# Attention and a blocked convolution on one core: the spread of the row maximum and of the row sum over the partitions

## The chip, the core and the metric

The kernel runs on one core of a Trainium2 chip. The metric is the device time of one execution in microseconds (us). The core's engines work side by side, each through its own queue of instructions in order: TensorE (PE, with its weight loads as PEld), VectorE (DVE), ScalarE (ACT), GpSimd (POOL) and SyncE (SP), which issues the transfers. An instruction waits at the head of its engine's queue until the semaphores that it names have reached their values, and all that stands behind it in that queue waits too.

## The reference

```python
# x: (4, 512, 64, 64) float32; n = h*w = 4096 pixels, CI = 128
q = wq @ xf + bq;  k = wk @ xf + bk;  v = wv @ xf + bv      # (b, 128, n)
attn = softmax(einsum('bci,bcj->bij', q, k), axis=-1)       # (b, n, n)
out = einsum('bcj,bij->bci', v, attn)
x = wo @ out + bo + xf                                      # layer 0
# layer 1: four blocks of 128 channels, each with its own 128x128 matrix
out = einsum('bhwij,ijk->bhwik', x.reshape(4 blocks of 128 channels), wc)
return gelu(x + out)                                        # exact gelu
```

For every one of the 4096 pixels of an image (a query) the kernel needs 4096 scores, their maximum, the exponentials of the scores less the maximum, the sum of these, and their product with the values.

## The kernel before, in words

The work is staged as 4 images of 8 chunks; a chunk is 512 queries against all 4096 keys of its image. Scores are kept with the keys on the 128 partitions and the 512 queries as columns, 32 blocks of 128 keys taken in 16 pairs. Products that need float precision and speed are split: each operand is a high and a low part (names ending in `_hi` and `_lo`), and three matmuls take the place of one (`split_product`, lines 324 to 326).

Because keys lie on partitions, the maximum over keys has two steps. VectorE takes the running maximum over the 32 blocks, element by element, into `max_sb` (128x512, line 780). What is left is a maximum across the 128 partitions for each of the 512 queries: TensorE transposes `max_sb` in four blocks (`max_transpose`, line 383), VectorE reduces each block along its free axis into a column per block, `max_col` (128x4, line 819), and multiplies the identity by the columns, which gives four diagonal blocks, `max_diag` (128x512, line 813). TensorE multiplies a matrix of ones with it (`max_broadcast`, line 388): now every partition of `max_ps` holds the maximum of all 512 queries. ScalarE copies that to `max_all` (line 573), GpSimd subtracts it from the scores in `s_sb` (lines 676 and 679), ScalarE takes exponentials (lines 560, 566, 569), and TensorE multiplies them with the values into `pv_ps` (lines 375 and 324 to 326; `values`).

The sum goes the same way without a transpose: VectorE adds the exponentials over the 32 blocks into `sum_sb` (128x512, the last addition, `total`, at line 808), and one matmul with ones (`sum_broadcast`, line 395) adds across partitions and spreads in one go. VectorE takes the reciprocal of 128x512 out of `sum_ps` (line 826, into `rsum_all`) and multiplies `pv_ps` by it (line 829); this quotient, called `a`, is split by ScalarE and GpSimd (`split_a`), and the second layer, `second_layer`, multiplies it with `woM`, adds the image's own data `x_raw` times `M_sb`, and ScalarE applies the gelu (line 578) and SyncE stores it.

The kernel is a pipeline over chunks. While the values of chunk g are made, the scores of chunk g+1 are made pair by pair between them, and GpSimd, ScalarE and VectorE work on both. Each engine has a fixed order, written out by hand in its own section, with the same shape: `chunk` (16 pairs) and, behind it, `between`, the boundary between two chunks. In `between` TensorE runs the second layer of chunk g-1 in four pieces, the transposes of the maximum before the fourth, then the spread of the maximum of chunk g+1 and the spread of the sum of chunk g. The values of a chunk's last pair stand before `between`, or, in the chunks that have a second layer, a chunk ahead and queries to project (`late`), behind it.

In each image the first chunk has no second layer before it, chunks 1 to 5 are the middle chunks, a loop, and have everything; chunk 6 projects no queries; chunk 7 has no chunk ahead, makes keys and values of the next image beside its own values (`keys_values`, from data that SyncE loads into `s_sb`, line 221), and is followed by `first_scores`, the 16 pairs of scores for the next image's first chunk with no values between them. The first image is preceded by a setup with its own `first_scores`. A boundary that spreads a maximum thus comes once in the setup and 7 times in each image, one in each image's chunk 7 spreads a sum alone, and `first_scores` of a later image spreads a maximum alone.

The names that matter below: `max_ps` and `sum_ps` are two banks of 128x512 in the accumulator memory; `s_ps` is the double buffer of the scores, copied to `s_sb` by ScalarE (line 546); the scores of pair p wait for the copy of pair p-2.

## Time and profile before

| | before |
|---|---|
| median of 3 runs | 2269.79 us (2267.95 to 2270.68) |
| span of the profiled execution | 2268.4 us, 30578 instructions |
| TensorE matmuls (PE) | 2149.1 us busy, 95%, 8364 |
| TensorE weight loads (PEld) | 1491.6 us, 66%, 8364 |
| VectorE (DVE) | 1927.7 us, 85%, 2898 |
| ScalarE (ACT) | 1696.2 us, 75%, 2669 |
| GpSimd (POOL) | 1413.6 us, 62%, 695 |
| transfers | 132.50 MB, mean 58 GB/s |

The busy time of an engine is that of its instructions, overlaps counted once; shares are of the span. The durations come from one execution under the profiler, and its span of 2268.4 us is the time that they add up to. Matmuls are pipelined: the time between two starts is the turn of a matmul in the queue, and its own duration is longer than that.

### The profile page before, as it was taken

What the parts mean: (1) busy time and instruction counts of PE and PEld (TensorE: products, weight loads), DVE (VectorE), ACT (ScalarE), POOL (GpSimd) and SP (SyncE); (2) the same over time, 40 slices, a digit from 0 to 9 for tenths busy, and PEclk for the clock granted to TensorE, in tenths of its full rate; (3) what the DMA queues carried; (4) which work ended last, traced back from release to release, by engine and by line L of the source; (5) the groups of instructions that cost most, each with busy time, mean ns of one, the idle gap of its engine ahead of it and who ended that gap; (6) DMA issues with size and microseconds to landing.
All of it is one profiled execution on the core that took longest, in us unless ns stands there. A gap on an engine that the chain in (4) does not pass through costs nothing.

```text
span 2268.4 us, 30578 instructions
## 1 busy us (share of the span) xinstructions
PE 2149.1 (95%) x8364; PEld 1491.6 (66%) x8364; DVE 1927.7 (85%) x2898; ACT 1696.2 (75%) x2669; POOL 1413.6 (62%) x695
## 2 busy tenths in 40 slices
PE   7999999998999999999899999999989999999996
PEld 6766666665766666666576666666667666666653
DVE  4589999998769999999867999999986889999994
ACT  3478888886567888888557788888855878888874
POOL 0077777774236777776605677777660767777764
PEclk9999999999999999999899999999989999999998
DMA  4100111113220111111322011111032101111111
GB/s 153 56 19 20 55 55 46 46 56 111 76 94 20 41 52 40 52 55 38 112 78 91 20 56 55 55 55 42 34 114 90 56 19 56 55 55 55 56 38 56
DMA packets 68065, 132.50 MB, mean 58 GB/s; under 512 B 3072, under 2 KB 4096, under 8 KB 67968
## 3 DMA queue, kind: packets, MB, share of 16 engines
q1 hardware_dynamic: 67968, 131.35, 17.3%
q8 instruction: 44, 0.72, 0.1%
q14 instruction: 53, 0.43, 0.1%
HBM read 97.78 MB, written 33.55 MB: 58 GB/s over the span
## 4 chain that ended last, share of the span: by engine, by line
PE 73%; POOL 13%; issue 6%; DVE 4%; ACT 3%; DMA 1%; DVEq 0%; SPq 0%; ACTq 0%; POOLq 0%
PE pv_ps L375 14%; PE s_ps L324 12%; PE s_ps L326 11%; PE s_ps L325 11%; POOL s_sb L679 9%; PE s_ps L351 5%; PE s_ps L402 4%; PE pv_ps L324 4%; PE pv_ps L325 4%; PE pv_ps L326 4%; POOL s_sb L676 3%; PE max_ps L388 2%; DVE max_ps L780 1%; ACT s_sb L546 1%; DVE xs_lo L735 1%
## 5 line engine op out<-in xcount | busy, mean ns | idle before, releaser
L679 POOL TENSOR_TENSOR s_sb<-s_sb,max_all 128x1024 f32<-128x1024 f32 x480 | 1158.2, 2443 | 0.0
L780 DVE TENSOR_TENSOR max_ps<-s_sb,max_ps 128x512 f32<-128x512 f32 x928 | 636.1, 685 | 7.9 <-ACT s_sb L546 0.6
L375 PE MATMUL pv_ps<-p_nat,v_nat 128*128 128x512 f32 x1024 | 530.2, 599 | 25.3 <-DVE rsum_all L829 23.3
L546 ACT ACTIVATE s_sb<-s_ps 128x1024 f32<-128x1024 f32 x512 | 519.6, 1015 | 28.2 <-PE s_ps L326 25.7
L324 PE MATMUL s_ps<-q_hi,k_lo 128*128 128x512 f32 x1024 | 407.9, 398 | 14.3 <-ACT s_sb L546 7.2
L324 PE MATMUL pv_ps<-p_hi,v_lo 128*128 128x512 f32 x512 | 404.9, 791 | 9.6 <-DVE p_lo L795 9.3
L326 PE MATMUL s_ps<-q_hi,k_hi 128*128 128x512 f32 x1024 | 405.5, 396 | 0.0
L325 PE MATMUL s_ps<-q_lo,k_hi 128*128 128x512 f32 x1024 | 404.3, 395 | 0.0
L795 DVE TENSOR_TENSOR p_lo<-p_ps,p_hi 128x512 fp32r<-128x512 f32 x512 | 348.7, 681 | 52.9 <-ACT p_ps L569 48.9
L560 ACT ACTIVATE p_nat<-s_sb 128x512 f32<-128x512 f32 x512 | 320.1, 625 | 93.0 <-POOL s_sb L679 85.5
L676 POOL TENSOR_TENSOR s_sb<-s_sb,max_all 128x512 f32<-128x512 f32 x64 | 80.6, 1281 | 486.1 <-ACT max_all L573 486.1
L569 ACT ACTIVATE p_ps<-s_sb 128x512 f32<-128x512 f32 x512 | 304.9, 596 | 79.7 <-DVE sum_sb L803 79.7
L566 ACT ACTIVATE p_hi<-s_sb 128x512 fp32r<-128x512 f32 x512 | 319.0, 623 | 18.5 <-POOL s_sb L676 18.5
L803 DVE TENSOR_TENSOR sum_sb<-p_ps,sum_sb 128x512 f32<-128x512 f32 x480 | 325.5, 678 | 0.0
L789 DVE TENSOR_TENSOR sum_ps<-p_nat,sum_ps 128x512 f32<-128x512 f32 x448 | 305.5, 682 | 3.4 <-ACT p_nat L560 1.1
L375 PEld LDWEIGHTS pv_ps<-p_nat,v_nat 128*128 128x128 f32 x1024 | 191.1, 190 | 88.5 <-issue 27.1
L324 PEld LDWEIGHTS s_ps<-q_hi,k_lo 128*128 128x128 f32 x1024 | 193.8, 189 | 82.6 <-ACT s_sb L546 25.7
L325 PEld LDWEIGHTS s_ps<-q_lo,k_hi 128*128 128x128 f32 x1024 | 193.1, 189 | 44.8 <-issue 1.8
L326 PEld LDWEIGHTS s_ps<-q_hi,k_hi 128*128 128x128 f32 x1024 | 193.4, 189 | 41.9
L325 PE MATMUL pv_ps<-p_lo,v_hi 128*128 128x512 f32 x512 | 203.9, 398 | 0.0
L326 PE MATMUL pv_ps<-p_hi,v_hi 128*128 128x512 f32 x512 | 203.5, 397 | 0.0
L666 POOL TENSOR_TENSOR a_lo<-rsum_all,a_hi 128x512 fp32r<-128x512 f32 x32 | 41.2, 1288 | 259.4 <-ACT a_hi L583 259.4
(75 smaller groups left out, 2674.8 us busy)
## 6 DMA issues: line engine op xcount, KB each, us to landing
x_raw<-in_x_dram SPq DMA_DIRECT2D x60, 1024.0 KB, 5.5
s_sb<-in_x_dram SPq DMA_DIRECT2D x32, 1024.0 KB, 5.6
out_dram<-x_raw SPq DMA_DIRECT2D x32, 1024.0 KB, 4.2
s_sb<-in_L_conv_wq_dram SPq DMA_DIRECT2D x1, 256.0 KB, 2.7
s_sb<-in_L_conv_wk_dram SPq DMA_DIRECT2D x1, 256.0 KB, 3.1
s_sb<-in_L_conv_wv_dram SPq DMA_DIRECT2D x1, 256.0 KB, 4.6
s_sb<-in_L_conv_wo_dram SPq DMA_DIRECT2D x1, 256.0 KB, 6.8
M_sb<-in_L_conv_wc_dram SPq DMA_DIRECT2D x1, 256.0 KB, 6.7
```

What stands on the lines that cost most here:

```text
L324: pe.matmul(o, a_lo, b_hi, start=start, stop=False, **more)
L325: pe.matmul(o, a_hi, b_lo, start=False, stop=False, **more)
L326: return pe.matmul(o, a_hi, b_hi, start=False, stop=stop, **more)
L375: pe.matmul(pv_ps[:, :], v_nat[:, p, :], p_nat[:, r, :], start=(p == 0), stop=False)
L546: act.activation(s_sb[:, p, :, :], s_ps[:, p % 2, :, :], ACT.Copy).then_inc(s_saved, 1)
L560: act.activation(p_nat[:, p % RING, :], s_sb[:, p, 0, :], ACT.Exp).then_inc(expn_done, 1)
L566: act.activation(p_hi[:, p % RING, :], s_sb[:, p, 1, :], ACT.Exp)
L679: pool.tensor_tensor(s_sb[:, p, :, :], s_sb[:, p, :, :], max_all[:, None, :].broadcast_to([P, 2, QC]), ALU.subtract)\
L780: dve.tensor_tensor(to[:, :], s_sb[:, p, h, :], before, ALU.max).then_inc(max_done, 1)
L789: dve.tensor_tensor(sum_ps[:, :], tile, sum_ps[:, :], ALU.add).then_inc(sum_done, 1)
L795: dve.tensor_tensor(p_lo[:, p % RING, :], p_ps[:, :], p_hi[:, p % RING, :].bitcast(fp32), ALU.subtract).then_inc(p_lo_done, 1)
L803: dve.tensor_tensor(sum_sb[:, :], p_ps[:, :], before, ALU.add).then_inc(sum2_done, 1)
```

## The change

The sum of a chunk no longer goes through one matmul with ones. TensorE takes the four blocks of `sum_sb` as stationary operands and a single column of ones as the moving one (`sum_columns`): the sums of 512 queries come out as 128x4, queries on partitions. VectorE inverts this small tile into `rsum_col`. Then the inverses are spread over all partitions by four matmuls (`broadcast_column`): the stationary operand is one column repeated 128 times, the moving one the identity, and each gives 128 columns of `sum_ps`. ScalarE copies that into `rsum_all`, behind its copy of the maximum, and VectorE multiplies as before. The maximum is spread in the same way from `max_col`, so VectorE makes no diagonal any more. `ones` shrinks to one column, and `max_diag` is gone.

```diff
-        ones = sb("ones", [P, P])
+        ones = sb("ones", [P, 1])
...
-        max_diag = sb("max_diag", [P, PT, P])
+        rsum_col = sb("rsum_col", [P, PT])
...
@@ -384,16 +385,27 @@
                 mm.then_inc(maxt_ready, 1)
 
             def max_broadcast(g):
-                pe.wait_ge(maxdiag_done, g + 1)
-                pe.matmul(max_ps[:, :], ones[:, :], max_diag[:, :, :].rearrange("p k j -> p (k j)"),
-                          start=True, stop=True)\
-                  .then_inc(maxb_ready, 1)
+                pe.wait_ge(maxcol_done, g + 1)
+                broadcast_column(max_ps, max_col).then_inc(maxb_ready, 1)
+
+            def broadcast_column(to, column):
+
+                for k in range(PT):
+                    mm = pe.matmul(to[:, k * P:(k + 1) * P], column[:, k:k + 1].broadcast_to([P, P]),
+                                   ident[:, :], start=True, stop=True)
+                return mm
+
+            def sum_columns(g):
+
+                pe.wait_ge(total_done, g + 1)
+                for k in range(PT):
+                    mm = pe.matmul(sum_ps[:, k:k + 1], sum_sb[:, k * P:(k + 1) * P], ones[:, :],
+                                   start=True, stop=True)
+                mm.then_inc(sumc_ready, 1)
 
             def sum_broadcast(g):
-
-                pe.wait_ge(total_done, g + 1)
-                pe.matmul(sum_ps[:, :], ones[:, :], sum_sb[:, :], start=True, stop=True)\
-                  .then_inc(sumb_ready, 1)
+                pe.wait_ge(rcol_done, g + 1)
+                broadcast_column(sum_ps, rsum_col).then_inc(sumb_ready, 1)
 
             def second_layer(c, g):
                 if g is not None:
@@ -418,6 +430,8 @@
                 if maximum is not None:
                     max_transpose(maximum)
                 second_layer(3, y)
+                if total is not None:
+                    sum_columns(total)
                 if maximum is not None:
                     max_broadcast(maximum)
 
@@ -582,13 +596,20 @@
                 act.wait_ge(a_done, START + g + 1)
                 act.activation(a_hi[:, :], rsum_all[:, :], ACT.Copy).then_inc(a_hi_done, 1)
 
-            def between(y, maximum):
+            def sum_broadcast(g):
+                act.wait_ge(sumb_ready, g + 1)
+                act.activation(rsum_all[:, :], sum_ps[:, :], ACT.Copy).then_inc(rsum_saved, 1)
+
+            def between(y, maximum, total):
                 second_layer(0, y)
                 second_layer(1, y)
                 second_layer(2, y)
                 second_layer(3, y)
                 if maximum is not None:
                     max_broadcast(maximum)
+                if total is not None:
+                    act.wait_ge(a_lo_done, START + total)
+                    sum_broadcast(total)
 
             def chunk(m, g, ahead, project, renew, y):
 
@@ -611,7 +632,7 @@
                     for t in RENEWED_LAST:
                         renew_step(t, renew, g + 1 + t)
                     renew_step(CHUNKS, renew, g + 1 + CHUNKS)
-                between(g - 1 if y else None, g + 1 if ahead else None)
+                between(g - 1 if y else None, g + 1 if ahead else None, g)
 
             def first_scores(m, g0, y):
                 for p in range(PAIRS):
@@ -621,7 +642,7 @@
                     if SPLIT_AT <= p < SPLIT_AT + CT:
                         split_x(p - SPLIT_AT, m + 1)
                 queries(g0 + 1)
-                between(y, g0)
+                between(y, g0, None)
 
             def image(b, last):
                 g0 = b * CHUNKS
@@ -635,7 +656,7 @@
                     first_scores(m0 + CHUNKS - 1, g0 + CHUNKS, g0 + CHUNKS - 1)
                 else:
                     split_a(g0 + CHUNKS - 1)
-                    between(g0 + CHUNKS - 1, None)
+                    between(g0 + CHUNKS - 1, None, None)
 
             act.wait_ge(b_loaded, 16 * 3)
             for t in range(CHUNKS):
@@ -808,23 +829,14 @@
                 dve.tensor_tensor(sum_sb[:, :], sum_ps[:, :], sum_sb[:, :], ALU.add)\
                    .then_inc(total_done, 1)
 
-            def to_diagonal(column, diag, done):
-
-                dve.tensor_tensor(diag[:, :, :], ident[:, None, :].broadcast_to([P, PT, P]),
-                                  column[:, :, None].broadcast_to([P, PT, P]), ALU.mult)\
-                   .then_inc(done, 1)
-
             def max_columns(g):
                 dve.wait_ge(maxt_ready, g + 1)
                 dve.tensor_reduce(max_col[:, :], max_t, AX.X, ALU.max).then_inc(maxcol_done, 1)
-                dve.wait_ge(maxcol_done, g + 1)
-                to_diagonal(max_col, max_diag, maxdiag_done)
 
             def normalise(g):
-                dve.wait_ge(sumb_ready, g + 1)
-                dve.wait_ge(a_lo_done, START + g)
-                dve.reciprocal(rsum_all[:, :], sum_ps[:, :]).then_inc(rsum_done, 1)
-                dve.wait_ge(rsum_done, g + 1)
+                dve.wait_ge(sumc_ready, g + 1)
+                dve.reciprocal(rsum_col[:, :], sum_ps[:, 0:PT]).then_inc(rcol_done, 1)
+                dve.wait_ge(rsum_saved, g + 1)
                 dve.wait_ge(pv_done, START + PAIRS * (g + 1))
                 dve.tensor_tensor(rsum_all[:, :], pv_ps[:, :], rsum_all[:, :], ALU.mult)\
                    .then_inc(a_done, 1)
```

The order on TensorE at the end of a middle chunk, before: L383 are the transposes of the maximum, L402 and L324 to L326 the second layer's fourth piece, L388 and L395 the two spreads, L375 the values of the last pair.

```order
L383 MATMUL max_ps<-ident,max_sb 128x128 [waits max_done]
L383 MATMUL max_ps<-ident,max_sb 128x128 x3
L402 MATMUL s_ps<-x_raw,M_sb 128x512
L324 MATMUL s_ps<-a_hi,woM_lo 128x512
L325 MATMUL s_ps<-a_lo,woM_hi 128x512
L326 MATMUL s_ps<-a_hi,woM_hi 128x512
L388 MATMUL max_ps<-max_diag,ones 128x512 [waits maxdiag_done]
L395 MATMUL sum_ps<-sum_sb,ones 128x512 [waits total_done]
L374 REGISTER_ALU
L375 MATMUL pv_ps<-p_nat,v_nat 128x512 [waits expn_done]
```

The same place after the change, where L402 are the sums, L394 both spreads and L414 the first matmul of the second layer's piece:

```order
L384 MATMUL max_ps<-ident,max_sb 128x128 [waits max_done]
L384 MATMUL max_ps<-ident,max_sb 128x128 x3
L414 MATMUL s_ps<-x_raw,M_sb 128x512
L325 MATMUL s_ps<-a_hi,woM_lo 128x512
L326 MATMUL s_ps<-a_lo,woM_hi 128x512
L327 MATMUL s_ps<-a_hi,woM_hi 128x512
L402 MATMUL sum_ps<-ones,sum_sb 128x1 [waits total_done]
L402 MATMUL sum_ps<-ones,sum_sb 128x1 x3
L394 MATMUL max_ps<-ident,max_col 128x128 [waits maxcol_done]
L394 MATMUL max_ps<-ident,max_col 128x128 x3
L394 MATMUL sum_ps<-ident,rsum_col 128x128 [waits rcol_done]
L394 MATMUL sum_ps<-ident,rsum_col 128x128 x3
```

Two matmuls have become twelve. The four sums have moved ahead of the maximum's spread; the spread of the inverses waits for VectorE and stands ahead of the last pair's values.

On ScalarE, before, at the boundary behind an image's chunk 6: the last gelu (L578), the copy of the maximum (L573), and then the exponentials of the next chunk.

```order
L578 ACTIVATE x_raw<-s_ps,y_bias 128x512 [waits y_ready]
L572 REGISTER_ALU
L573 ACTIVATE max_all<-max_ps 128x512 [waits maxb_ready]
L560 ACT_TABLE_LOAD
L560 ACTIVATE p_nat<-s_sb 128x512 [waits first_sub_done]
L566 ACTIVATE p_hi<-s_sb 128x512 [waits sub_done]
L569 ACTIVATE p_ps<-s_sb 128x512
```

After the change, at the same boundary:

```order
L592 ACTIVATE x_raw<-s_ps,y_bias 128x512 [waits y_ready]
L586 REGISTER_ALU
L587 ACTIVATE max_all<-max_ps 128x512 [waits maxb_ready]
L601 ACTIVATE rsum_all<-sum_ps 128x512 [waits sumb_ready,a_lo_done]
L574 ACT_TABLE_LOAD
L574 ACTIVATE p_nat<-s_sb 128x512 [waits first_sub_done]
L580 ACTIVATE p_hi<-s_sb 128x512 [waits sub_done]
L583 ACTIVATE p_ps<-s_sb 128x512
```

The copy of the spread inverses has come between the copy of the maximum and the load of the exponential's table. On VectorE the diagonal (L813) is gone, the reciprocal of 128x512 (L826) has become one of 128x4, and it still stands between the reduction of the maximum and the quotient.

## Rows read from the trace of the kernel before

**Rows 1.** Windows: stretch, length, busy PE PEld DVE ACT POOL, PEclk, DMA, GB/s

```profile
231.33:290.65 59.32, 59.04 (x217) 40.02 (x216) 54.71 (x84) 49.69 (x77) 44.64 (x22) 1.00 0.16 53
633.24:666.42 33.18, 32.90 (x134) 23.62 (x134) 27.64 (x36) 21.77 (x26) 6.36 (x5) 1.00 0.28 96
725.80:729.20 3.40, 2.88 (x5) 1.33 (x5) 0.46 (x1) 0.75 (x2) 0.10 (x1) 0.50 0.02 5
```

**Rows 2.** TensorE's timeline, end of a middle chunk: start, us, line, what [idle before, releaser]

```profile
229.82 0.40 PE L326 MATMUL s_ps<-a_hi,woM_hi 128*128 128x512 f32 x1
230.16 1.12 PE L388 MATMUL max_ps<-max_diag,ones 128*128 128x512 f32 x2
231.13 1.02 PE L395 MATMUL sum_ps<-sum_sb,ones 128*128 128x512 f32 x2
231.98 0.59 PE L375 MATMUL pv_ps<-p_nat,v_nat 128*128 128x512 f32 x1
...
236.04 0.39 PE L326 MATMUL s_ps<-q_hi,k_hi 128*128 128x512 f32 x1
236.49 1.12 PE L375 MATMUL pv_ps<-p_nat,v_nat 128*128 128x512 f32 x2
...
238.52 0.51 PE L324 MATMUL s_ps<-q_hi,k_lo 128*128 128x512 f32 x1 [0.22 <-ACT s_sb L546]
```

**Rows 3.** ScalarE's timeline, the same place

```profile
231.33 0.60 ACT L573 ACTIVATE max_all<-max_ps 128x512 f32<-128x512 f32 x1 [0.38 <-PE max_ps L388]
231.94 1.28 ACT L560 ACT_TABLE_LOAD   x1
233.31 0.63 ACT L560 ACTIVATE p_nat<-s_sb 128x512 f32<-128x512 f32 x1
...
236.92 0.63 ACT L560 ACTIVATE p_nat<-s_sb 128x512 f32<-128x512 f32 x1 [1.24 <-POOL s_sb L679]
237.46 1.01 ACT L546 ACTIVATE s_sb<-s_ps 128x1024 f32<-128x1024 f32 x1
```

**Rows 4.** Chain that ended last: start, us, engine, line, count

```profile
553.87 3.57 PE s_ps L351 x32
```

**Rows 5.** Timeline of all engines in the setup, the bias products of one column

```profile
56.09 0.28 PE L315 MATMUL max_ps<-bv_c,woM_lo 128*128 128x1 f32 x2
...
58.47 0.36 PE L319 MATMUL max_ps<-bo_c,M_sb 128*128 128x1 f32 x2
58.66 0.19 PEld L324 LDWEIGHTS s_ps<-xs_hi,wT_lo 128*128 128x128 f32 x1
...
58.87 0.16 DVE L725 COPY y_bias<-max_ps 128x4 f32<-128x4 f32 x1 [1.39 <-PE max_ps L319]
```

**Rows 6.** Groups by line, VectorE: busy us, mean ns; idle before

```profile
L826 DVE RECIPROCAL rsum_all<-sum_ps 128x512 f32<-128x512 f32 x32 | 107.4, 3357 | 93.6 <-PE sum_ps L395 93.6
```

**Rows 7.** Timeline of all engines, the boundary into an image's last chunk

```profile
531.62 2.07 PE L375 MATMUL pv_ps<-p_nat,v_nat 128*128 128x512 f32 x2 [4.26 <-DVE rsum_all L829]
...
533.86 5.03 SPq L221 DMA_DIRECT2D s_sb<-in_x_dram  x2
...
541.96 0.50 PE L324 MATMUL s_ps<-xs_hi,wT_lo 128*128 128x512 f32 x1 [1.83 <-DVE xs_lo L735]
```

**Rows 8.** Timeline of all engines, the second image's first boundary

```profile
724.15 0.66 PE L383 MATMUL max_ps<-ident,max_sb 128*128 128x128 f32 x4 [2.06 <-DVE max_sb L780]
...
725.57 0.69 DVE L813 TENSOR_TENSOR max_diag<-ident,max_col 128x512 f32<-128x512 f32 x1
...
726.32 2.08 PE L388 MATMUL max_ps<-max_diag,ones 128*128 128x512 f32 x2 [1.51 <-DVE max_diag L813]
...
728.43 0.60 ACT L573 ACTIVATE max_all<-max_ps 128x512 f32<-128x512 f32 x1 [7.17 <-PE max_ps L388]
```

**Rows 9.** TensorE's timeline, from an image's last second layer to the next's scores

```profile
632.30 1.02 PE L395 MATMUL sum_ps<-sum_sb,ones 128*128 128x512 f32 x2
633.24 0.50 PE L324 MATMUL s_ps<-q_hi,k_lo 128*128 128x512 f32 x1
```

More of the change, by code:

```diff
@@ L162, in attention_conv_kernel @@
         maxcol_done = sem("maxcol_done")
-        maxdiag_done = sem("maxdiag_done")
         maxb_ready = sem("maxb_ready")
@@ L175, in attention_conv_kernel @@
         total_done = sem("total_done")
+        sumc_ready = sem("sumc_ready")
+        rcol_done = sem("rcol_done")
         sumb_ready = sem("sumb_ready")
-        rsum_done = sem("rsum_done")
+        rsum_saved = sem("rsum_saved")
         a_done = sem("a_done")
```

## The prediction

> **What bounds the kernel now.** I read four views in this order. First the table of windows [rows 1]: a middle chunk lasts 59.32 us and TensorE is busy for 59.04 of it; the stretch in which an image's scores are first made is 33.18 us with 32.90 busy, VectorE 27.64. So TensorE's own queue sets the pace there, and what the change adds to that queue counts unless it fills a wait. Second, TensorE's timeline at the end of a middle chunk [rows 2], to find the few waits that are left. Third, ScalarE's timeline there [rows 3], to see who ends them. Fourth, TensorE's timeline where an image begins, ends and hands over, one place at a time below.
>
> In rows 2 the reader should see that the last second-layer matmul starts at 229.82 and is done with the queue by 230.06 (a pass of that kind takes its turn in 0.23 to 0.24), that the maximum is spread at 230.16 (0.1 us of waiting for the diagonal), the sum at 231.13, and the last values of the chunk start at 231.98. Two short waits follow: before 236.49 (0.2 us, for the quotient `a`: the pass of 236.04 ends its turn at 236.27) and before 238.52, the third pair of scores, released by ScalarE's copy. Nothing else waits until the next boundary. Rows 3 show the chain behind that last wait: ScalarE copies the maximum at 231.33, GpSimd subtracts it, ScalarE's second exponential starts at 236.92 only when GpSimd is done, then the copy at 237.46, then the scores at 238.52. From the copy of the maximum to those scores it is 7.19 us, none of which the change shortens. So at this boundary the moment that counts is when `max_ps` holds the spread maximum.
>
> **The price of the new operations.** A float matmul of 128x128 is two passes in the trace. 32 such passes took 3.57 us [rows 4], 0.112 each, so a column spread over four blocks is 8 x 0.112 = 0.89 us, against 2 passes of 0.43 (231.13 to 231.98) for one spread before. For the new sums of 128x1 the trace has a nearest kin: 24 passes with one moving column start between 56.09 and 58.58 (the second of the last pair, 58.47 and one step) [rows 5], 23 steps of 0.108; the four blocks are 0.87 us. They are as dear as 128 columns, because each brings its own stationary block. A reader starts 0.29 us after the last of such short passes: VectorE's copy at 58.87 behind the pass of 58.58 [rows 5]; I take 0.3. The reciprocal of 128x512 takes 3357 ns [rows 6]; of 128x4 the trace has none, but the copy at 58.87 has that shape and took 0.16 us [rows 5]; with 4/512 of the long one that is 0.16 to 0.19. The ScalarE copy of the sum is one like the copy of the maximum, 0.60 us.
>
> The Trainium skill (TensorE: Matmul & The Clock Gate, Back-to-back issue gap) gives matmuls of up to 64 columns an issue floor of about 25 ns. By it the eight passes would be 0.2 us, not 0.87; rows 5 show 0.108 apiece when every pass has its own weights, so I keep the row, and make the cheap case a rival.
>
> **A middle boundary, 20 of them (five per image).** The sums stand ahead of the maximum in TensorE's queue. 230.06 + 0.87 = 230.93: the maximum's spread starts (no wait: the diagonal that it waited for before 230.16 is gone, and its column was there earlier). Its last pass starts at 231.71, ScalarE copies at 232.01 in place of 231.33: +0.68. The sum's spread ends at 232.71 (+0.73). The third scores then start 7.19 after the copy, at 239.20. TensorE by itself would get there at 232.71 + 4.29 (last values and two pairs of scores, 231.98 to 236.27) + 1.6 (the next pair's values: 0.85 and three turns of 0.24) = 238.6. So the chain decides and the boundary costs 0.68; had TensorE decided, 0.1. The gain at 236.49 is covered by the later wait. Bounds: 0.1 below (TensorE's pace), and above, with the sums' weight loads of 0.19 us [rows 5] one after another and none beside a matmul, 0.68 + 8 x 0.08 = 1.3; I take the value of the row that has these very passes. In ScalarE's queue the new copy waits for the sum's spread (ready 232.9, done 233.5) and delays the table load (1.28 us) and the first exponential to 234.9 instead of 233.31; behind it stand two more exponentials (0.54 each), free at 236.5, still ahead of GpSimd's release, which moves to 237.6. That is the cover: 1.1 us; without it the boundary would cost what exceeds it. The product `a` waits for the copy and the last values and is done at 235.2, earlier than before. 20 x 0.68 = 13.6.
>
> The Trainium skill (ScalarE: Activation LUTs, What ACT_TABLE_LOAD costs) puts a table switch at 2.66 us with its drain. Rows 3 show 1.28 and the exponential 0.08 us later at most. By the page the queue would be free at 237.9, 0.3 past GpSimd's release; this is the rival on the table load below.
>
> **Into the last chunk of an image, 4.** TensorE waits 4.26 us for the quotient before 531.62 [rows 7], and that wait goes. But next it waits for the new image's data at 541.96 (1.83 us idle), and that load is issued at 533.86, after the second exponentials, the same chain from the maximum. It starts 0.68 later; the returned wait is spent waiting for it. 4 x 0.68 = 2.7. Were the wait really returned, the first exponential (after copy, copy, load and 0.6 for itself) would still hold the values until 530.6, a gain of 1.0.
>
> **First boundary of an image, 4.** There is no second layer to cover the maximum: TensorE idles 1.51 us for the diagonal before 726.32 [rows 8], and waits for the quotient later. The diagonal's 0.73 us (0.69 and a start of 0.04) goes, and the sums fit in what is left: the transposes from 724.15 end near 724.7, the sums at 725.6, and the spread starts there, 726.32 less 0.73. With the granted clock at 1.00 (2.4 GHz) its last pass starts at 726.4 and ScalarE copies at 726.7, against 728.43: 1.7 earlier. Before, TensorE had idled 2.06 and 1.51 us, the clock stood at 0.50 (1.2 GHz) from 725.80 to 729.20 [rows 1], and the two passes took 2.08 us. If that level stays, a pass is 0.21 and the copy 0.9 earlier. The quotient is no longer late; the chain of 7.2 is, and the third scores come earlier by the same 0.9 to 1.7. I take 1.4, near the middle, since the sums fill part of the idling but not its first 2 us: -5.6. The very first image opens alike, without the sums: -1.0, an estimate from the same rows.
>
> **Into a new image's scores, 3.** No maximum is spread here, so the three steps of the sum stand in a row on a full queue. Sums from 632.30 [rows 9]; their last pass at 633.06; the reciprocal 0.29 later (58.47 plus one pass to 58.87 in rows 5), 0.16 long, 0.05 to TensorE: 633.56; spread 0.89: scores at 634.45 in place of 633.24, +1.2. VectorE's 4 us less is worth nothing here: it is idle for 5.5 of this stretch and TensorE for 0.3 [rows 1]. 3 x 1.2 = 3.6. At the end of the last image the store and load behind the sum hide it: 0.
>
> **Sum.** 13.6 + 2.7 - 5.6 - 1.0 + 3.6 = 13.3 us, on the profiled span of 2268.4: 2281.7. The timed median, 2269.79, is 1.4 above that span; so 2283.
>
> **Rivals.**
> - *One-column matmuls are nearly free.* In rows 5 the last pair of passes spans 0.36 us, a step of 0.11 and 0.25 for the second; the first pair spans 0.28, so its step was 0.03. If every pass cost 0.03, the sums are 0.24 and the middle boundary costs 0.06, the start of an image's scores 0.6: 1.2 + 0.2 + 1.8 - 5.6 - 1.0 = -3.4, 2266: not slower. It decides if the sums take under about 0.3 us. Against it: 24 passes in 2.6 us.
> - *TensorE, not the maximum's chain, sets the third scores.* Then a middle boundary costs 0.1: 2 + 2.7 + 3.6 - 6.6 = +1.7, 2271.5. For it: the idle time there is short. Against it: the row names ScalarE as releaser.
> - *A column repeated 128 times loads slowly.* No row shows such a stationary operand. At the 0.19 us of one weight load unoverlapped, a spread is 1.52 in place of 0.89, a middle boundary 1.31, the start of an image's scores 1.8, a first boundary -0.8: 24 x 1.31 + 3 x 1.8 - 4 x 0.8 - 0.4 = +33, 2303.
> - *The table load becomes the end* (it takes 2.66): 24 x 0.3 more than forecast, 2290.
>
> **Chances.** Forecast 0.70, free sums 0.09, TensorE's pace 0.09, slow columns 0.06, table load 0.06. The forecast alone spans 2277 to 2289 (the first boundaries at 0.9 or 1.7, and 1 or 2 us an image by where the clock falls after waits like those of rows 7 and 8). The range goes to 2270 below, for the second rival and part of the first, and to 2291 above. 0.2% is 4.5 us, about what a measurement of this kernel can tell from no change. Under 2265.3 lies a part of the first rival, 0.06; between, the rest of it and the second, 0.16; slower 0.78.
>
> **What would show it.** In the changed profile: the eight one-column passes take 0.87 us and lie between the last second-layer matmul and the maximum; the copy of the maximum starts 1.95 us after that matmul's turn ends (now 1.27); the third scores follow the copy by 7.2; the middle chunk is near 60.0 us; the wait for `a` is gone everywhere, and in the last chunk the first load is 0.7 us later. It is wrong if the middle chunk is not longer, if the first boundary gains more than 2 us, or if the exponentials follow the table load and not GpSimd.

## The result: 0.52% slower, and where the time stands in the profile after

The changed kernel takes 2281.53 us (median of 4 runs, 2280.04 to 2285.03) against 2269.76 (4 runs, 2267.95 to 2270.68): a ratio of 1.0052, interval 1.0038 to 1.0066. The forecast was 2283, and slower. The profiled execution has a span of 2278.9 us against 2268.4, 10.5 more; the prediction's sum was 13.3.

The page's head, with the engines' busy time, shows that the change does to each engine what it says:

```profile
span 2278.9 us, 31864 instructions
PE 2167.9 (95%) x9004; PEld 1553.8 (68%) x9004; DVE 1807.7 (79%) x2866; ACT 1710.9 (75%) x2701; POOL 1413.8 (62%) x695
```

VectorE has lost 120 us of work and the kernel has become longer: VectorE was not what it waited for. TensorE has 640 more passes and 18.8 us more of busy time.

A middle chunk, from one copy of the maximum to the next, in the windows (stretch, length, busy us of PE, PEld, DVE, ACT and POOL, clock, DMA share, GB/s):

```profile
228.45:288.44 59.99, 59.52 (x238) 42.09 (x237) 50.93 (x83) 50.17 (x78) 44.63 (x22) 1.00 0.16 53
```

It was 59.32 [rows 1]. TensorE is busy for 59.52 of it, so it now stands idle for about 0.5 us where it had 0.3. TensorE's timeline at the end of a middle chunk answers to rows 2:

```profile
226.24 0.40 PE L327 MATMUL s_ps<-a_hi,woM_hi 128*128 128x512 f32 x1
226.47 0.95 PE L402 MATMUL sum_ps<-ones,sum_sb 128*128 128x1 f32 x8
227.28 1.14 PE L394 MATMUL max_ps<-ident,max_col 128*128 128x128 f32 x8
228.25 1.06 PE L394 MATMUL sum_ps<-ident,rsum_col 128*128 128x128 f32 x8
229.15 1.02 PE L376 MATMUL pv_ps<-p_nat,v_nat 128*128 128x512 f32 x2
...
233.23 0.39 PE L327 MATMUL s_ps<-q_hi,k_hi 128*128 128x512 f32 x1
233.46 1.02 PE L376 MATMUL pv_ps<-p_nat,v_nat 128*128 128x512 f32 x2
...
235.65 0.50 PE L325 MATMUL s_ps<-q_hi,k_lo 128*128 128x512 f32 x1 [0.47 <-ACT s_sb L560]
```

The reader is to see three things. The eight one-column passes hold the queue from 226.47 until the maximum's spread at 227.28, 0.81 us. The wait for the quotient before the second pair's values is gone: they start at 233.46, one turn of 0.23 behind the pass of 233.23, where in rows 2 they started at 236.49, 0.45 behind the pass of 236.04. And the wait before the third scores, released by ScalarE's copy, has grown from 0.22 to 0.47: that is where the returned time is lost again. ScalarE's timeline there answers to rows 3:

```profile
228.45 0.60 ACT L587 ACTIVATE max_all<-max_ps 128x512 f32<-128x512 f32 x1 [1.10 <-PE max_ps L394]
229.41 0.60 ACT L601 ACTIVATE rsum_all<-sum_ps 128x512 f32<-128x512 f32 x1 [0.36 <-PE sum_ps L394]
230.02 1.28 ACT L574 ACT_TABLE_LOAD   x1
231.32 0.63 ACT L574 ACTIVATE p_nat<-s_sb 128x512 f32<-128x512 f32 x1
...
234.05 0.63 ACT L574 ACTIVATE p_nat<-s_sb 128x512 f32<-128x512 f32 x1 [1.09 <-POOL s_sb L700]
234.59 1.01 ACT L560 ACTIVATE s_sb<-s_ps 128x1024 f32<-128x1024 f32 x1
```

From the copy of the maximum to the third scores it is 235.65 - 228.45 = 7.20 us, as before (7.19). The copy itself comes 228.45 - 226.47 = 1.98 us after the last second-layer pass has had its turn (1.27 before). The second exponential still waits for GpSimd, 1.09 us, in spite of the new copy ahead of the table load.

At the boundary into an image's last chunk (TensorE and SyncE, answering to rows 7) the long wait for the quotient has gone, a wait for the first exponential stands in its place, and the wait for the next image's data is as it was:

```profile
530.79 1.10 PE L376 MATMUL pv_ps<-p_nat,v_nat 128*128 128x512 f32 x2 [2.78 <-ACT p_nat L574]
534.48 0.37 SPq L222 DMA_DIRECT2D s_sb<-in_x_dram  x1
542.58 0.63 PE L325 MATMUL s_ps<-xs_hi,wT_lo 128*128 128x512 f32 x1 [1.86 <-DVE xs_lo L756]
```

The second image's first boundary (TensorE and ScalarE, answering to rows 8): the sums fit between the transposes and the reduced column, the spread follows without a wait for a diagonal, and ScalarE copies 3.00 us after the transposes where it took 4.28.

```profile
724.91 0.66 PE L384 MATMUL max_ps<-ident,max_sb 128*128 128x128 f32 x4 [2.06 <-DVE max_sb L801]
725.52 1.05 PE L402 MATMUL sum_ps<-ones,sum_sb 128*128 128x1 f32 x8
726.43 1.45 PE L394 MATMUL max_ps<-ident,max_col 128*128 128x128 f32 x8
...
727.91 0.60 ACT L587 ACTIVATE max_all<-max_ps 128x512 f32<-128x512 f32 x1 [5.89 <-PE max_ps L394]
```

From an image's last second layer to the next image's scores (TensorE, answering to rows 9), the three steps stand in a row and TensorE waits for the reciprocal; sums to scores is 2.13 us where one spread took 0.94:

```profile
632.08 0.95 PE L402 MATMUL sum_ps<-ones,sum_sb 128*128 128x1 f32 x8
633.30 1.16 PE L394 MATMUL sum_ps<-ident,rsum_col 128*128 128x128 f32 x8 [0.28 <-DVE rsum_col L838]
634.21 0.48 PE L325 MATMUL s_ps<-q_hi,k_lo 128*128 128x512 f32 x1
```

Laid out by the starts of the 32 copies of the maximum, the 10.5 us are: the 24 steps that end at a middle boundary or at the one into the last chunk, +0.64 to +0.73 each, together +16.6; the four steps that end at a first boundary, -1.08, -1.28, -1.44 and -1.92, together -5.7 (the first of them begins at the setup's copy); the setup, -2.4; the three steps from an image's last copy to the next image's first, +0.14, +0.30 and +0.44, together +0.9; the end, +1.2.

### The profile page after: what moved, and what is told of

Same layout as the page of the kernel before. It is cut to its first block, busy times and chain, and to the rows that moved or that the text cites. A ratio compares the mean times of both kernels' runs of the same rounds, so it can differ in the third digit from the quotient of the medians.

```text
span 2278.9 us, 31864 instructions
## 1 busy us (share of the span) xinstructions
PE 2167.9 (95%) x9004; PEld 1553.8 (68%) x9004; DVE 1807.7 (79%) x2866; ACT 1710.9 (75%) x2701; POOL 1413.8 (62%) x695
## 4 chain that ended last, share of the span: by engine, by line
PE 72%; POOL 14%; issue 6%; ACT 3%; DVE 3%; DMA 1%; ACTq 0%; SPq 0%; DVEq 0%; POOLq 0%
PE pv_ps L376 14%; PE s_ps L325 12%; PE s_ps L327 11%; PE s_ps L326 11%; POOL s_sb L700 10%; PE s_ps L352 5%; PE s_ps L414 4%; PE pv_ps L325 4%; PE pv_ps L326 4%; PE pv_ps L327 4%; POOL s_sb L697 3%; PE max_ps L394 1%; ACT s_sb L560 1%; DVE max_ps L801 1%; PE sum_ps L402 1%
## 5 line engine op out<-in xcount | busy, mean ns | idle before, releaser
L325 PE MATMUL pv_ps<-p_hi,v_lo 128*128 128x512 f32 x512 | 398.7, 779 | 17.6 <-DVE p_lo L816 17.3
L326 PE MATMUL s_ps<-q_lo,k_hi 128*128 128x512 f32 x1024 | 403.9, 394 | 0.0
L326 PEld LDWEIGHTS s_ps<-q_lo,k_hi 128*128 128x128 f32 x1024 | 193.4, 189 | 43.2
L325 PEld LDWEIGHTS pv_ps<-p_hi,v_lo 128*128 128x128 f32 x512 | 96.6, 189 | 163.7 <-issue 101.5
L326 PE MATMUL pv_ps<-p_lo,v_hi 128*128 128x512 f32 x512 | 203.8, 398 | 0.0
```

Source lines behind the costliest of these rows:

```text
L325: pe.matmul(o, a_lo, b_hi, start=start, stop=False, **more)
L326: pe.matmul(o, a_hi, b_lo, start=False, stop=False, **more)
```

## Experiments

Four theories could make a middle boundary cost 0.69 us. Mine: the maximum's spread comes later by the sums ahead of it, and the chain behind its copy is what the third scores wait for. Rivals: ScalarE's new copy delays the exponentials; TensorE's added turns cost it by themselves; the spread from a repeated column is what is slow. The timed runs of the kernel before in these sessions have medians of 2269.9, 2270.1 and 2270.3 us. After each expectation stands the middle chunk in the windows, with the columns as above.

### The sums behind the maximum's spread

```diff
-                if total is not None:
-                    sum_columns(total)
                 if maximum is not None:
                     max_broadcast(maximum)
+                if total is not None:
+                    sum_columns(total)
                 if total is not None:
                     sum_broadcast(total)
```

> The changed kernel, with the four sums moved from ahead of the maximum's spread to behind it on TensorE; nothing else. Theory (the moment at which the maximum is spread sets the third scores, until TensorE's own queue is later): at a middle boundary ScalarE copies the maximum 0.69 us earlier than in the changed kernel, but TensorE now stands idle some 0.35 us for the reciprocal between the sums and the spread of the inverses, so its queue reaches the third scores at +0.45 and decides: the middle chunk goes from 59.99 to about 59.8, the boundary into the last chunk gains the whole 0.69, the median is about 2275 us. Rival one (ScalarE's extra copy ahead of the exponentials is what costs the 0.69): that copy comes 0.45 us later still, middle chunk 60.0 to 60.4, median 2281 to 2292. Rival two (the added turns on TensorE cost it, whatever waits for the maximum): the turns stay and an idle 0.35 is added, middle chunk 60.3, median 2290.

Measured: 2280.29 us, ratio to the kernel before 1.0050 (1.0038 to 1.0062).

```profile
230.79:290.50 59.71, 59.44 (x238) 42.24 (x237) 50.29 (x83) 50.09 (x78) 44.60 (x22) 1.00 0.16 53
```

The middle chunk did what the theory said (59.71, 59.8 expected), and neither rival allows a shorter one. The total did not: 2280, not 2275. The boundaries into the last chunk gained 0.27 us each, as a middle one, and not the whole 0.69. And the steps from the first boundaries to the next copy lost 2.6 together: they grew by 1.10 in three images and fell by 0.74 in the third. ScalarE's timeline at the second image's first boundary shows what stands there; first this run, then the changed kernel:

```profile
728.92 0.60 ACT L587 ACTIVATE max_all<-max_ps 128x512 f32<-128x512 f32 x1 [5.65 <-PE max_ps L394]
732.84 0.60 ACT L601 ACTIVATE rsum_all<-sum_ps 128x512 f32<-128x512 f32 x1 [3.31 <-PE sum_ps L394]
733.45 1.28 ACT L574 ACT_TABLE_LOAD   x1
734.75 0.63 ACT L574 ACTIVATE p_nat<-s_sb 128x512 f32<-128x512 f32 x1
```

```profile
727.91 0.60 ACT L587 ACTIVATE max_all<-max_ps 128x512 f32<-128x512 f32 x1 [5.89 <-PE max_ps L394]
729.68 0.60 ACT L601 ACTIVATE rsum_all<-sum_ps 128x512 f32<-128x512 f32 x1 [1.17 <-PE sum_ps L394]
730.30 1.28 ACT L574 ACT_TABLE_LOAD   x1
731.59 0.64 ACT L574 ACTIVATE p_nat<-s_sb 128x512 f32<-128x512 f32 x1
```

ScalarE waits at its copy of the inverses for 3.31 us, and the table load and the first exponential wait behind it: 5.83 us from the maximum's copy to the first exponential, against 3.68. But the third image, where the step did not grow, has the same order. What differs is the granted clock. In the two us behind the copy, the second image (first row) makes 8 passes at 0.50 and the third 16 at 1.00:

```profile
728.92:730.92 2.00, 1.73 (x8) 1.64 (x9) 0.18 (x1) 0.60 (x1) 1.32 (x2) 0.50 0.00 0
1288.21:1290.21 2.00, 1.73 (x16) 1.64 (x15) 0.18 (x1) 0.60 (x1) 1.32 (x2) 1.00 0.00 0
```

So the lower clock decides whether the gain is lost there, and the expectation had overlooked it. Whether ScalarE's late copy or TensorE's own slow passes hold up the rest of the step is not shown by this run; the next one moves ScalarE's copy behind the first exponential.

### Further, the spread of the inverses behind the last values, and ScalarE's copy later

```diff
                 if maximum is not None:
                     max_broadcast(maximum)
                 if total is not None:
                     sum_columns(total)
+                if late:
+                    values(LAST, total)
                 if total is not None:
                     sum_broadcast(total)
-                if late:
-                    values(LAST, total)
```

and on ScalarE

```diff
-                if total is not None:
+                if total is not None and maximum is None:
                     act.wait_ge(a_lo_done, START + total)
                     sum_broadcast(total)
...
                     exp_whole(p, g)
+                    if p == 0 and y:
+                        act.wait_ge(a_lo_done, START + g - 1)
+                        sum_broadcast(g - 1)
```

> As the run with the sums behind the maximum's spread, and further: the spread of the inverses stands behind the values of the chunk's last pair, where these come in the boundary, so that they cover the reciprocal; ScalarE copies the inverses behind the first exponential of the next chunk instead of ahead of it. Theory: the maximum is copied 0.69 us earlier than in the changed kernel and TensorE has no idle time, so both the chain and the queue reach the third scores about 0.6 us earlier: middle chunk 59.4, median 2267, about the time of the kernel before. Rival one (ScalarE's copy): the copy no longer delays the exponentials, the same 59.3. Rival two (TensorE's added turns): the turns are all there, middle chunk 60.0, median 2281.

Measured: 2271.48 us, ratio 1.0007 (0.9998 to 1.0016).

```profile
228.11:287.41 59.30, 59.30 (x238) 42.17 (x237) 50.83 (x83) 50.16 (x79) 44.61 (x22) 1.00 0.16 53
```

The middle chunk is 59.30: the whole 0.69 has come back, with the same twelve matmuls as the changed kernel. That sinks the rival of TensorE's added turns. TensorE is now busy for all of it, so nothing more is to be had there by order alone. The total is 4 us above the expectation. In the profile the steps behind the first boundaries of the second to fourth image stand out: 60.93, 60.72 and 60.93 us, 4.7 more than three middle ones. There the passes run near half the clock: it is 0.50 in the first row below and 0.62 in the second, both of the second image, and TensorE is not idle in the second. The third row is the first image's place of the second row; its clock is 1.00, TensorE has time to spare, and its step is 59.08:

```profile
726.16:728.50 2.34, 2.07 (x10) 1.98 (x11) 0.18 (x1) 2.25 (x3) 1.66 (x2) 0.50 0.00 0
728.50:733.50 5.00, 5.00 (x19) 4.20 (x19) 2.48 (x4) 3.46 (x7) 5.00 (x3) 0.62 0.00 0
171.37:176.37 5.00, 4.31 (x18) 2.89 (x17) 2.85 (x5) 3.62 (x7) 5.00 (x3) 1.00 0.00 0
```

In the run before, with ScalarE's copy ahead of the exponentials, the second image's step was 61.08. So moving ScalarE's copy gave 0.15 us at most there, and the rest is TensorE's own lateness at the lower clock: the rival of ScalarE's copy does not explain the loss at this place either.

### ScalarE's copy later, and nothing else

The changed kernel with the second diff of the run before, on ScalarE, and without the first: TensorE's order is untouched.

> The changed kernel, with ScalarE's copy of the inverses moved behind the first exponential of the next chunk in the boundaries that spread a maximum; TensorE's order untouched. Theory: at a middle boundary the copy and the table load were covered (the second exponential waits 1.1 us for GpSimd), so the middle chunk stays at 59.99 and the first boundaries stay within 0.3: 2281 us, 2277 to 2284. Rival (ScalarE's copy is what costs): middle chunk 59.3, 2265.

Measured: 2282.72 us, ratio 1.0054 (1.0040 to 1.0067).

```profile
231.09:291.07 59.98, 59.52 (x238) 42.09 (x237) 50.91 (x83) 50.19 (x79) 44.63 (x22) 1.00 0.16 52
```

No change in a middle chunk, and steps within 0.05 of the changed kernel's into the first boundaries of the second to fourth image. The first image's is 59.77 against 58.27, but the changed kernel's own second profile, below, has 59.15 there. In the changed kernel itself, ScalarE's extra copy is covered, as the prediction held.

### The two halves alone

The maximum's half: the kernel before with

```diff
-                pe.wait_ge(maxdiag_done, g + 1)
-                pe.matmul(max_ps[:, :], ones[:, :], max_diag[:, :, :].rearrange("p k j -> p (k j)"),
-                          start=True, stop=True).then_inc(maxb_ready, 1)
+                pe.wait_ge(maxcol_done, g + 1)
+                for k in range(PT):
+                    mm = pe.matmul(max_ps[:, k * P:(k + 1) * P],
+                                   max_col[:, k:k + 1].broadcast_to([P, P]), ident[:, :],
+                                   start=True, stop=True)
+                mm.then_inc(maxb_ready, 1)
```

and no `to_diagonal` on VectorE.

> The kernel before with one half of the change: the maximum spread by four matmuls from its column, without the diagonal; the sum as before (one matmul with ones, reciprocal of 128x512). Theory: the spread takes 0.89 us against 0.97 with its wait, so a middle chunk is as before, 59.3 less at most 0.1; the first boundary of an image gains the diagonal's 0.73 us and perhaps 0.2 more, five times with the setup's: about 2264 us, 2260 to 2268. Rival two (TensorE's added turns) has 0.04 us of turns: no change, 2270. Rival three (the column repeated 128 times is what loads slowly): slower than before.

Measured: 2260.17 us, ratio 0.9951 (0.9938 to 0.9964).

```profile
229.07:288.19 59.12, 58.83 (x223) 40.61 (x222) 54.01 (x83) 49.67 (x77) 44.64 (x22) 1.00 0.16 53
```

The sum's half: the changed kernel with

```diff
-                pe.wait_ge(maxcol_done, g + 1)
-                broadcast_column(max_ps, max_col).then_inc(maxb_ready, 1)
+                pe.wait_ge(maxdiag_done, g + 1)
+                pe.matmul(max_ps[:, :], ones[:, :], max_diag[:, :, :].rearrange("p k j -> p (k j)"),
+                          start=True, stop=True).then_inc(maxb_ready, 1)
```

and VectorE's `to_diagonal` as in the kernel before.

> The changed kernel with the other half alone: the sum by columns, inverted at 128x4 and spread by four matmuls; the maximum through the diagonal and one matmul as in the kernel before. Theory: the eight short passes delay the maximum's spread by 0.87 less the 0.1 that it waited for the diagonal, so a middle chunk is 60.0 to 60.1, 24 boundaries cost 0.75 each, the first boundaries gain nothing, three starts of an image's scores cost 1.2: about 2289 us, 2284 to 2293. If the maximum's half were what costs, it would be near 2270.

Measured: 2286.31 us, ratio 1.0071 (1.0058 to 1.0084).

```profile
233.17:293.12 59.95, 59.47 (x232) 41.58 (x231) 51.61 (x84) 50.17 (x78) 44.61 (x22) 1.00 0.16 53
```

So the change is a gain of 9.7 us and a loss of 16.4 tied together. The maximum's half shortens a middle chunk by 0.2 and the step into each first boundary by 0.4 to 1.1; the rival of the slow repeated column is out. It gained 4 us more than expected: 3.1 us of the profile's 9.7 lie in the three steps from one image to the next. In two of these the 32 passes that project the next image's values took 3.46 us from the first start to the last, as against 5.09 in all three before: that is the clock, of which the last runs below tell. The sum's half costs 0.56 to 0.70 at each of the 24 boundaries. The two add to +6.7, not to the +11.8 that the whole measures, 5.1 apart. Most of that is at the 24 boundaries, where the profiles have -3.2 and +15.5 for the halves and +16.6 for the whole, 4.3 apart: with the sums ahead of it, the maximum's spread waits for no diagonal, and it takes 0.94 through the diagonal as against 0.97 from the column, so there is nothing left for the maximum's half to save.

### A shorter spread of the maximum, without and with the sum's half

If the moment of the maximum's spread is what counts, a shorter spread must show in full. A maximum that is rounded the same way for all keys of a query changes numerator and sum alike, so it may pass TensorE in the type that takes one pass:

```diff
-        max_col = sb("max_col", [P, PT])
+        max_col = sb("max_col", [P, PT], fp32r)
+        ident_r = sb("ident_r", [P, P], fp32r)
...
-                                   max_col[:, k:k + 1].broadcast_to([P, P]), ident[:, :],
+                                   max_col[:, k:k + 1].broadcast_to([P, P]), ident_r[:, :],
```

First on the kernel with the maximum's half alone:

> The kernel with the maximum's half of the change alone, with the column of the maximum and the identity in the type that TensorE takes in one pass: four passes of 128 columns in place of eight. Theory: weight loads set these passes at 0.11 each, so the spread is 0.44 instead of 0.89, copy and queue 0.45 earlier: middle chunk 58.7 (that kernel has 59.12), first boundaries 0.4 to 0.9 earlier: 2247 us (2243 to 2252). Rival (a pass is set by its columns, and two passes of half the work cost the same as one): middle chunk 59.1, 2260.

Measured: 2244.56 us, ratio 0.9886 (0.9871 to 0.9901), the fastest of all.

```profile
226.72:285.54 58.82, 58.41 (x219) 40.17 (x218) 54.00 (x83) 49.57 (x78) 44.59 (x22) 1.00 0.16 53
```

TensorE and ScalarE at the end of that chunk's predecessor:

```profile
225.94 0.56 PE L389 MATMUL max_ps<-ident_r,max_col 128*128 128x128 f32 x4
226.14 0.69 ACT L580 ACTIVATE x_raw<-s_ps,y_bias 128x512 f32<-128x512 f32 x1 [1.32 <-PE s_ps L326]
226.33 1.07 PE L397 MATMUL sum_ps<-sum_sb,ones 128*128 128x512 f32 x2
226.72 0.59 ACT L575 ACTIVATE max_all<-max_ps 128x512 f32<-128x512 f32 x1
```

Four passes take 0.39 (225.94 to 226.33), but the chunk gained 0.30, not the 0.42 expected (59.12 to 58.7): the copy at 226.72 carries no wait for TensorE any more, it starts when ScalarE has done with the last gelu of the second layer. The wait has passed to ScalarE's own queue.

The same on the kernel with the sums behind the maximum and the inverses spread last:

> The kernel with the sums behind the maximum's spread and the spread of the inverses behind the last values, and the maximum in the type of one pass as in the run before. Theory: as there, 0.45 us a boundary off 59.30: middle chunk 58.85, about 2258 us (2253 to 2263), so the sum's half still costs time against leaving it as it was. Rival (with the sums out of the way of the maximum the sum's half is a gain, since VectorE's reciprocal of 3.4 us is gone): faster than the run before, under 2247.

Measured: 2252.82 us, ratio 0.9927 (0.9913 to 0.9941).

```profile
227.10:285.92 58.82, 58.82 (x234) 41.70 (x234) 50.93 (x83) 50.04 (x80) 44.63 (x22) 1.00 0.16 53
```

The same 58.82 in a middle chunk; the total is 5 us below the expected time and just outside its range. Best placed, the sum's half costs nothing in a middle chunk, and gains nothing. The 8 us between the two runs lie elsewhere, in the profiles above all in the steps behind the four first boundaries (5.2 us; the granted clock is 0.50 in the two us behind each of these copies) and in the three steps to a new image (3.8), where the sum's three steps stand in a row. The rival of a gain by the freed VectorE falls.

Last, the kernel before with the diagonal in that type and one pass of 512 columns:

```diff
-        max_diag = sb("max_diag", [P, PT, P])
+        max_diag = sb("max_diag", [P, PT, P], fp32r)
+        ones_r = sb("ones_r", [P, P], fp32r)
...
-                pe.matmul(max_ps[:, :], ones[:, :], max_diag
+                pe.matmul(max_ps[:, :], ones_r[:, :], max_diag
```

> The kernel before, with the diagonal and a matrix of ones in the type that TensorE takes in one pass, so that the maximum is spread in one pass of 512 columns and not two; the maximum is rounded by it, the same for all keys of a query. Theory (the moment of the maximum's spread, and TensorE's own queue, set a middle boundary): one turn of 0.24 in place of two of 0.43 and a start, so the copy is some 0.6 us earlier; the queue then still has the wait for the diagonal and for the quotient: middle chunk 58.8 to 58.9, about 2255 us (2250 to 2260), some 10 us behind the four passes from the column, which need no diagonal. Rival (GpSimd or ScalarE set the pace there): middle chunk 59.3, 2269.

Measured: 2248.90 us, ratio 0.9907 (0.9890 to 0.9923), 6 us below the expected time.

```profile
228.62:287.43 58.81, 58.40 (x216) 39.82 (x215) 54.69 (x84) 49.59 (x79) 44.63 (x22) 1.00 0.16 53
```

The same middle chunk once more, by a third way to get the maximum spread early. It is 4 us behind the four passes, not the 10 that were expected; the total's miss lies outside the middle chunks. In the profile the three steps from one image to the next are 4.2 us shorter than before and the steps into the first boundaries 7.0; in two of the former the clock helped by some 1.1 each (next section), and how much it did in the latter stays open.

### The clock where the next image's values are projected

Both kernels once more, with no edit, since the three steps from one image to the next had come out 0.8 to 1.1 us shorter than worked out.

> The changed kernel once more, for a second profile. Open is whether the granted clock in the stretch where the next image's values are projected (0.53 in the kernel before, 1.00 in the changed kernel, some 0.9 to 1.2 us an image) belongs to the kernel or to the run. If to the kernel: the three steps from an image's last maximum to the next image's first are 140.7 to 141.0 us again. If to the run: some of them are near 142.

> The kernel before once more, for a second profile. If the clock in the stretch where the next image's values are projected belongs to the kernel: the three steps from an image's last maximum to the next image's first are 140.5 us again. If to the run: some of them are near 139.4, as in the kernel with the maximum's half alone.

Measured: the changed kernel 2283.56 us and 2282.4 of span; its three steps from an image's last copy to the next one's first are 141.30, 141.33 and 141.43 us. The kernel before 2268.73 and 2266.2 of span; 140.19, 140.13 and 141.01. Neither run shows the values that were set as marks, 142 and 139.4. But the windows of the stretch, of the kernel before, the changed kernel and the changed kernel again, settle what was open:

```profile
575.90:579.20 3.30, 3.30 (x18) 3.30 (x18) 3.24 (x6) 2.92 (x6) 3.30 (x3) 0.53 0.25 38
```

```profile
576.10:579.40 3.30, 3.30 (x32) 3.30 (x31) 3.23 (x6) 2.14 (x4) 3.30 (x2) 1.00 0.01 2
```

```profile
577.90:581.20 3.30, 3.30 (x19) 3.30 (x18) 3.23 (x6) 2.42 (x5) 3.30 (x3) 0.55 0.06 16
```

All three rows lie within the projection of the values. TensorE makes 32 passes in 3.3 us at 2.4 GHz and 18 or 19 near 1.2. The same program had the one in one execution and the other in the next, so this belongs to the run and not to the kernel. It changes even within one execution, where its price can be read: with the spread of the inverses behind the last values, the projection's 32 passes took 5.09, 3.46 and 5.09 us from the first start to the last, and the three steps 141.73, 140.49 and 141.83; with the diagonal in one pass 3.46, 5.09 and 3.46, and 138.81, 139.85 and 138.72. So the low clock costs 1.0 to 1.3 us a step there. What decides it is open: TensorE's last wait ahead of the projection was 1.80 us in the first execution of the changed kernel and 1.81 in the second.

```profile
575.15 0.50 PE L325 MATMUL s_ps<-xs_hi,wT_lo 128*128 128x512 f32 x1 [1.80 <-DVE xs_lo L756]
```

```profile
576.67 0.50 PE L325 MATMUL s_ps<-xs_hi,wT_lo 128*128 128x512 f32 x1 [1.81 <-DVE xs_lo L756]
```

## Why the prediction held, and where it did not

**Prices.** The rows carried over. In a middle chunk the eight one-column passes took 0.81 us (0.87 predicted), the maximum's eight passes from a repeated column 0.97 and those of the inverses 0.90 (0.89), so that two small misses nearly cancel ahead of ScalarE's copy; the reciprocal of 128x4 took 0.18 (0.16 to 0.19), ScalarE's copy 0.60. The rivals of free sums and of slow columns ended with the first profile. The Trainium skill (TensorE: Matmul & The Clock Gate, Back-to-back issue gap) gives an issue floor of about 25 ns for such short matmuls. It did not show here, where every pass brings its own weights: 226.47 to 227.28 is 0.10 us a pass.

**A middle boundary.** 0.68 predicted, 0.64 to 0.73 measured, by the mechanism named: the copy 0.71 later after the second layer, the chain behind it unchanged at 7.2. The run with the inverses last shows that it is the place in the queue and not the number of turns; the run with ScalarE's copy later that the new copy was covered. The rival of the table load did not come about: the load took 1.28 us and the exponential followed 0.02 us behind it, at 231.32. The Trainium skill (ScalarE: Activation LUTs, What ACT_TABLE_LOAD costs) gives 2.66 us with the drain; from the load's start to the exponential's it is 1.30 here.

**Into the last chunk.** As predicted: 4.26 us of waiting for the quotient gone, 2.78 for the exponential in its place, and the load of the next image issued 0.62 us later on the span's clock (534.48 against 533.86 in [rows 7]), which is by how much the copy of the maximum before it was later (526.54 before, 527.16 now). So the boundary costs what that copy costs.

**First boundaries.** -5.6 predicted, -5.7 in the profile, and in part that is luck. From TensorE's transposes to ScalarE's copy it took 4.28, 4.28, 4.28 and 4.25 us in the four images before, and 3.16, 3.00, 2.82 and 3.93 after: the boundaries themselves gave 4.2. The rest lies in the fourth image ahead of the transposes: they come 56.85 us behind the last copy before and 55.24 after, but 55.25 in the second profile of the kernel before, so this belongs to the run. The term was mis-sized because its lower end was. Where the granted clock is 1.00 (second and third image of the changed kernel's second profile) the copy follows the transposes by 2.69 us, 1.6 earlier than before and near the predicted 1.7. Where it is 0.50 in the 1.5 us ahead of the copy (first image there) it follows by 4.05: 0.2 earlier, not 0.9. The prediction's 0.9 comes out with the spread's passes at 0.21 us and the sums' still at 0.11; the sums ran slower there too, 1.15 us from their first start to their last as against 0.80.

**The opening.** -1.0 predicted, -2.4 measured; the second profile of the changed kernel has its copy at 111.70 against 112.62, -0.9. Of the -2.4, 1.5 is there already at the setup's bias products (54.55 against 56.09), before TensorE comes to anything that the change touches.

**Into a new image's scores.** The step was right where it was worked out, +1.19 between sums and scores (1.2). Its term was not: +3.6 for three images, and the profile has +0.9, the second profile +2.5. In the first the clock fell in the projection of the values before and not after the change; the prediction had allowed 1 to 2 us an image for that in its range. In the second it fell there in both, and the steps are still only 0.79 to 0.85 longer. The two halves point to the rest, in the one step of each that has this low clock as before (the third image's): the sum's half alone is 1.13 longer there, the maximum's half alone 0.39 shorter. The step ends with a spread of the next image's maximum, and what that gains the term had left out.

**The end.** 0 predicted, +1.2 in the profile. The store and the load do hide the sum: from the last copy to the last second layer it is 59.64 us against 59.46. From there to the end it took 1.0 longer, and the granted clock is 0.60 in the second three us of that stretch where it was 0.93 before. The second profiles show the like, 14.7 against 13.4 us to the end; whether this belongs to the kernel stays open.

Taken together, the 24 boundaries carry the forecast: 16.3 predicted, +16.6 in the first profile and +16.8 in the second, by the mechanism named. The other terms, -3.0 predicted, came to -6.1 and -2.7. With them the sum of 13.3 stands between the 10.5 of the first profile of the changed kernel and the 14.0 of the second (2282.4 - 2268.4), and 1.5 above the 11.8 between the medians. Against the second profile of the kernel before, 2266.2, the same two are 12.7 and 16.2. What parts two profiles of one kernel is no effect of the change.

## What to carry to other kernels

A short matmul that brings its own weights is not cheap because it moves few columns: here a float pass took 0.10 to 0.11 us with 1 column as with 128, and four blocks of sums held TensorE's queue for 0.81 us, about as long as one full-width matmul (0.85). Ask of a new instruction first what stands behind it in the queue: eight such passes cost 0.7 us in a middle chunk because the maximum's spread, head of the longest chain, came behind them, and nothing there once they stood behind it and the wait for the reciprocal was covered (59.30 against 59.32). Work taken off an engine is worth nothing where the next wait is for another one: with and without VectorE's 3.4 us reciprocal the middle chunk was 58.82. A change of two halves is best measured as two: this one held a gain of 0.5% that the other half hid. And an order that fits at the full clock may not fit where the clock has just fallen: with the sums behind the maximum's spread, the steps behind the first boundaries took 59.1 to 59.3 us at 1.00 and 60.7 to 61.1 near 0.5.

## What the runs showed of the hardware

- A pass from a column repeated 128 times by its access pattern runs like any other: 32 float passes took 0.112 us each before [rows 4], and eight of these took 0.97 (227.28 to 228.25) and 0.90 us (228.25 to 229.15).
- A 128x128 matmul in the one-pass type keeps that price per pass: four passes in 0.39 us (225.94 to 226.33).
- The same program at the same place, behind the same 1.8 us of idling, ran once at a granted clock of 1.00 and once at 0.55, a difference of 1.0 to 1.3 us a step within one execution. Two profiles of the changed kernel differ by 3.5 us of span, two of the kernel before by 2.2.
- What that level costs at one place: behind a first boundary the same kernel's step was 59.26 us with the clock at 1.00 and 61.08 with it at 0.50 (sums behind the maximum's spread, third and second image).
